# Turning the row maxima with two accumulating transposes, and moving the value bias into the output bias row

### What is the reference?

```python
Q = (query @ Wq.T + bq).reshape(B, SQ, H, Dh).transpose(0, 2, 1, 3)
K = (key_value @ Wk.T + bk).reshape(B, SKV, H, Dh).transpose(0, 2, 1, 3)
V = (key_value @ Wv.T + bv).reshape(B, SKV, H, Dh).transpose(0, 2, 1, 3)
scores = jnp.einsum('bhqd,bhkd->bhqk', Q, K) / scale
weights = jax.nn.softmax(scores, axis=-1)
attn = jnp.einsum('bhqk,bhkd->bhqd', weights, V)
attn = attn.transpose(0, 2, 1, 3).reshape(B, SQ, H * Dh)
return attn @ Wo.T + bo
```

### What was edited?

The tile of maxima is widened from 48 to 144 columns per buffer, zero but for the 16 columns of maxima at 112. Two products with the identity (32 columns to 32 output rows) become two transposes of 128 columns each that add up in the same bank, so that the maxima arrive in the same rows as before. `add_bias` and its tile `aT1` go, and `out_product` reads the normalised values `au` as they are. Ahead of the expert network TensorE multiplies the value bias by the output weights, and VectorE adds the resulting row to the output bias row in `rows1`, which GpSimd later adds to the residual. Some tiles move to other allocation scopes.

```diff
--- before.py
+++ after.py
@@ -48,6 +48,7 @@
 ROWS = TERMS * HD
 SHIFT = 2
 TURNED = SHIFT * H
+MAX_AT = 128 - H
 Q_HIGH, Q_LOW = NR - 1, 0
 AHEAD = 3
 VW = NKT * D
@@ -154,11 +155,11 @@
     bitsf = sb(root, "bitsf", [128, NBITS])
     step_f = sb(root, "step_f", [128, ROUNDS, CANDS])
     step_i = sb(root, "step_i", [128, ROUNDS, CANDS], I32)
-    token5 = sb(root, "token5", [SQ, BE, 2 + NR], BF16)
     pos1 = sb(root, "pos1", [SQ, BE])
     ctx_all = sb(root, "ctx_all", [128, B, VW])
     ctx_of = lambda b: ctx_all[:, b, 0:KC * SK].rearrange("p (k c) -> p k c", k=KC)
     early = ExitStack()
+    token5 = sb(early, "token5", [SQ, BE, 2 + NR], BF16)
     wk1 = sb(early, "wk1", [128, KC, D])
     we = sb(early, "we", [128, 2, 2 * FC * D])
     we1 = we[:, :, 0:KC * F0].rearrange("p s (k f) -> p s k f", k=KC)
@@ -1000,6 +1001,7 @@
     outs_done = sem(ctx, "outs_done")
     added = sem(ctx, "added", 32)
     found_all = Chain(ctx, nc, "found_all", 3)
+    out_bias_done = sem(root, "out_bias_done")
     B_F, B_IDX, B_RT, B_OUT = [0, 1, 2, 3], 4, 5, [6, 7]
 
     @block.sync
@@ -1127,6 +1129,8 @@
 
         for s in range(2):
             find(0, s)
+        dve.tensor_tensor(rows1[0:SQ, 0:D], rows1[0:SQ, 0:D], banks[B_IDX][0:SQ, 128:128 + D], ALU.add)\
+            .then_inc(out_bias_done.sem, 1)
         for s in range(2):
             keep(0, s, True)
             find(1, s)
@@ -1194,6 +1198,9 @@
                                     start=(f == 0), stop=(f == FC - 1))
             ins.then_inc(fc2_ps.sem, 1)
 
+        for m in range(KC):
+            pe.matmul(banks[B_IDX][0:SQ, 128:128 + D], bv1[:, m:m + 1].broadcast_to([128, SQ]), wo1[:, m],
+                            start=(m == 0), stop=(m == KC - 1))
         pe.wait_ge(parts_done.sem, 4)
         find(0, 0)
         value(pe, 3, range(NKT), 0)
@@ -1228,6 +1235,8 @@
     mv = sb(root, "mv", [SQ, B, 2])
     ve = sb(root, "ve", [SQ, B])
     rs = sb(root, "rs", [SQ, B])
+    lower = sb(root, "lower", [128, 1])
+    own = sb(root, "own", [128, H], BF16)
     ctx, normal_ctx = ExitStack(), ExitStack()
     qp = sb(normal_ctx, "qp", [128, PAIRS, KC, NR, 2 * SQ], BF16)
     xn = sb(normal_ctx, "xn", [SQ, 2, 2, D])
@@ -1290,15 +1299,12 @@
     tile_sum = sb(ctx, "tile_sum", [KT, KC, HC * SQ])
     half_sum = sb(ctx, "half_sum", [KT, KC, HC * SQ])
     probs = sb(ctx, "probs", [KT, KC, NKT, HC * SQ])
-    mx = sb(ctx, "mx", [SQ, 2, 3 * H])
+    mx = sb(ctx, "mx", [SQ, 2, 128 + H])
     high = sb(ctx, "high", [128, SQ], BF16)
     shift = sb(ctx, "shift", [128, SQ], BF16)
-    lower = sb(ctx, "lower", [128, 1])
-    own = sb(ctx, "own", [128, H], BF16)
     first_exp = sb(ctx, "first_exp", [1, 1])
     rsum = sb(ctx, "rsum", [128, KC, SQ])
     au = sb(ctx, "au", [128, KC, SQ])
-    aT1 = sb(ctx, "aT1", [128, KC, SQ])
     xb1 = sb(ctx, "xb1", [SQ, 2, D])
 
     w_in = sem(root, "w_in", 16)
@@ -1333,7 +1339,6 @@
     sums_ps = sem(ctx, "sums_ps")
     rsum_done = sem(ctx, "rsum_done")
     au_done = sem(ctx, "au_done")
-    aT1_done = sem(ctx, "aT1_done")
     wo1_ps = sem(ctx, "wo1_ps")
     x3_done = sem(ctx, "x3_done")
     xb1_done = sem(ctx, "xb1_done")
@@ -1751,6 +1756,8 @@
 
             if b >= 2:
                 pool.wait_ge(x3_done.sem, x3_done.at(b - 2))
+            elif b == 0:
+                pool.wait_ge(out_bias_done.sem, out_bias_done.at(0))
             pool.tensor_tensor(xb1[:, b % 2], x_all[:, b], rows1[0:SQ, 0:D], ALU.add).then_inc(xb1_done.sem, 1)
 
         def add_tiles(n):
@@ -1844,15 +1851,6 @@
                 act.activation(qpk[ROWS:, n % AHEAD, heads], spread(shift[ROWS:], 1, count), ACT.Copy)\
                     .then_inc(spread_done.sem, 1)
 
-        def add_bias(n):
-
-            act.wait_ge(au_done.sem, au_done.at(n))
-            if n:
-                act.wait_ge(wo1_ps.sem, wo1_ps.at(n - 1))
-            for m in range(KC):
-                ins = act.activation(aT1[:, m], au[:, m], ACT.Identity, bias=bv1[:, m:m + 1])
-            ins.then_inc(aT1_done.sem, 1)
-
         def step(n):
             for u in range(UNITS):
                 m, t, g = unit(u)
@@ -1863,8 +1861,6 @@
                 act.activation(probs[:, m, t, g * HU * SQ:(g + 1) * HU * SQ],
                                banks[B_ST[u % 3]][0:KT, 0:HU * SQ], ACT.Exp, scale=SCALE)\
                     .then_inc(exp1_done.sem, 1)
-                if u == 5 and n:
-                    add_bias(n - 1)
                 if u == 2 and n >= SPLIT_FROM:
                     if n == SPLIT_FROM:
                         act.wait_ge(w_in.sem, w_in.at(WEIGHT_PARTS, 0))
@@ -1889,7 +1885,6 @@
             step(n)
         relu(act, 0, 0)
         relu(act, 0, 1)
-        add_bias(B - 1)
         relu(act, 0, 2)
         relu(act, 0, 3)
 
@@ -1953,7 +1948,7 @@
             if j == 0 and n == 0:
                 dve.wait_ge(lower_done.sem, lower_done.at(1))
             first = B_S[j % 2]
-            dve.tensor_reduce(mx[:, n % 2, H + 2 * j:H + 2 * j + 2], psum[0:SQ, first:first + 2, 0:SK], AX.X, ALU.max)\
+            dve.tensor_reduce(mx[:, n % 2, MAX_AT + 2 * j:MAX_AT + 2 * j + 2], psum[0:SQ, first:first + 2, 0:SK], AX.X, ALU.max)\
                 .then_inc(max_done.sem, 1)
 
         def shifts(n):
@@ -1980,7 +1975,7 @@
 
         def normalise(n):
             if n:
-                dve.wait_ge(aT1_done.sem, aT1_done.at(n - 1))
+                dve.wait_ge(wo1_ps.sem, wo1_ps.at(n - 1))
             dve.wait_ge(rsum_done.sem, rsum_done.at(n))
             dve.wait_ge(pv_ps.sem, pv_ps.at(n))
             dve.tensor_tensor(au[:], pv, rsum[:], ALU.mult).then_inc(au_done.sem, 1)
@@ -2127,8 +2122,8 @@
             if n:
                 pe.wait_ge(exp1_done.sem, exp1_done.at(n - 1, UNITS - 2))
             for r in range(SHIFT):
-                ins = pe.matmul(turned, mx[:, n % 2, (1 - r) * H:(3 - r) * H], ident[0:SQ, 0:SQ], start=(r == 0),
-                                stop=(r == SHIFT - 1), tile_position=(0, ROWS))
+                ins = pe.matmul(banks[B_ST[0]][:, 0:SQ], mx[:, n % 2, (1 - r) * H:(1 - r) * H + 128],
+                                ident[0:SQ, 0:SQ], start=(r == 0), stop=(r == SHIFT - 1), is_transpose=True)
             ins.then_inc(turn_ps.sem, 1)
 
         def transposed_scores(n, u):
@@ -2177,10 +2172,10 @@
                 ins.then_inc(sums_ps.sem, 1)
 
         def out_product(n):
-            pe.wait_ge(aT1_done.sem, aT1_done.at(n))
+            pe.wait_ge(au_done.sem, au_done.at(n))
             for half in range(2):
                 for m in range(KC):
-                    ins = pe.matmul(product_of(n)[:, half], aT1[:, m], wo1[:, m, half * 128:(half + 1) * 128],
+                    ins = pe.matmul(product_of(n)[:, half], au[:, m], wo1[:, m, half * 128:(half + 1) * 128],
                                     start=(m == 0), stop=(m == KC - 1))
             ins.then_inc(wo1_ps.sem, 1)
 
```

### What did one profiled run look like?

The page is one execution under the profiler, slowest core; times in us unless marked ns, Lnnn a source line. Parts: engine busy times, 40 slices in busy tenths (PEclk is TensorE's granted clock), DMA queues, the critical chain, the costliest instruction groups (busy, mean ns, idle before and its releaser), DMA issues.

```text
span 744.9 us, 16708 instructions
## 1 busy us (share of the span) xinstructions
PE 695.1 (93%) x6469; PEld 577.0 (77%) x6469; DVE 501.1 (67%) x1262; ACT 337.6 (45%) x691; POOL 294.8 (40%) x224
## 2 busy tenths in 40 slices
PE   5899999989999999999998999999988899999998
PEld 4678788865578899888785676666766787899998
DVE  4788888887862244301667878788888767767465
ACT  2122222237844122212766777778787452332323
POOL 2333333428851333323435778787868000000000
PEclk9999999999999999999998999999999999999999
DMA  9979000006867956541463887777670000000000
GB/s 287 358 237 53 26 26 26 26 25 172 208 154 155 249 163 211 167 138 19 107 150 71 152 168 163 163 163 140 149 143 3 2 1 14 1 26 1 26 13 27
DMA packets 65611, 81.55 MB, mean 109 GB/s; under 512 B 32018, under 2 KB 55154, under 8 KB 64226
## 3 DMA queue, kind: packets, MB, share of 16 engines
q1 hardware_dynamic: 62434, 72.68, 41.4%
q0 software_dynamic: 2816, 3.67, 2.6%
q10 hardware_dynamic: 288, 4.19, 1.3%
HBM read 60.45 MB, written 19.31 MB: 107 GB/s over the span
## 4 chain that ended last, share of the span: by engine, by line
PE 65%; DVE 18%; DMA 6%; issue 4%; ACT 4%; POOL 2%; SPq 0%; DVEq 0%; POOLq 0%; ACTq 0%
PE psum L1192 7%; PE psum L1177 7%; PE psum L855 6%; PE psum L2461 6%; DVE mx L1956 5%; PE psum L2160 5%; PE psum L1623 5%; DMA kparts_d<-kp 4%; PE psum L345 3%; PE psum L2121 3%; DVE rsum L1979 3%; PE psum L2183 2%; PE psum L887 2%; PE psum L1631 2%; PE psum L1644 2%
## 5 line engine op out<-in xcount | busy, mean ns | idle before, releaser
L1956 DVE TENSOR_REDUCE mx<-psum 112x2 f32<-112x750 f32 x128 | 113.5, 926 | 13.6 <-PE psum L2121 13.0
L1863 ACT ACTIVATE probs<-psum 125x448 f32<-125x448 f32 x192 | 91.1, 545 | 27.3 <-PE psum L2147 27.2
L855 PE MATMUL psum<-w_parts,c_parts 128*125 128x512 f32 x288 | 74.8, 412 | 9.6 <-DVE w_parts L623 7.9
L1761 POOL TENSOR_TENSOR half_sum<-probs 125x896 f32<-125x896 f32 x30 | 62.7, 2090 | 37.4 <-ACT probs L1863 37.4
L855 PEld LDWEIGHTS psum<-w_parts,c_parts 128*125 128x125 f32 x288 | 54.1, 192 | 24.0 <-DVE w_parts L623 7.9
L2121 PE MATMUL psum<-kpk,qpk 96*128 96x375 bf16 x256 | 61.5, 332 | 8.9 <-DVE mx L1956 8.8
L2147 PEld LDWEIGHTS psum<-qpk,kpk 128*128 128x128 bf16 x768 | 47.5, 100 | 25.7 <-issue 12.5
L2147 PE MATMUL psum<-qpk,kpk 128*128 128x112 bf16 x768 | 61.7, 217 | 5.3 <-ACT probs L1863 3.5
L1767 POOL TENSOR_TENSOR tile_sum<-half_sum,probs 125x896 f32<-125x896 f32 x30 | 62.5, 2085 | 2.4
L1465 ACT ACTIVATE ctx_all<-psum,cols 128x448 f32<-128x448 f32 (+1 forms) x40 | 22.4, 561 | 82.2 <-PE psum L1631 82.2
L1033 ACT ACTIVATE hT<-psum,b 128x224 f32<-128x224 f32 x64 | 25.2, 444 | 73.4 <-PE psum L1177 73.4
(11 more groups left out here) (237 smaller groups left out, 1479.9 us busy)
## 6 DMA issues: line engine op xcount, KB each, us to landing
we<-in_we SPq DMA_DIRECT2D x6, 2048.0 KB, 8.6
kparts_d<-kp SPq DMA_DIRECT2D x16, 562.5 KB, 5.3
kpk<-kparts_d SPq DMA_DIRECT2D x16, 562.5 KB, 6.3
ctx_all<-in_ctxT SPq DMA_DIRECT2D x16, 375.0 KB, 3.9
kpk<-kparts_d SPq DMA_DIRECT2D x16, 375.0 KB, 7.2
we<-in_we ACTq DMA_DIRECT2D x2, 2048.0 KB, 15.6
kpk<-kparts_d SPq DMA_DIRECT2D x16, 187.5 KB, 4.0
qparts_d<-qp SPq DMA_DIRECT2D x16, 168.0 KB, 3.5
```

Of the source, the lines that this page charges most:

```text
L855: ins = pe.matmul(banks[B_KV[t]][0:KT, :], parts_of[:, x, k, t * KT:(t + 1) * KT], w_parts[:, k, w], start=(k == 0 and (x, w) == SPLIT[0]) ...
L1761: pool.tensor_tensor(half_sum[:, m], probs[:, m, 0], probs[:, m, 1], ALU.add)\
L1863: act.activation(probs[:, m, t, g * HU * SQ:(g + 1) * HU * SQ], banks[B_ST[u % 3]][0:KT, 0:HU * SQ], ACT.Exp, scale=SCALE)\
L1956: dve.tensor_reduce(mx[:, n % 2, H + 2 * j:H + 2 * j + 2], psum[0:SQ, first:first + 2, 0:SK], AX.X, ALU.max)\
```

### How fast was the old version?

| what | value |
|---|---|
| time, median of 3 runs | 744.39 us (744.32 to 747.69) |
| the profiled execution: its time | 746.67 us |
| its span in the trace | 744.9 us |
| TensorE busy | 695.1 us (93%) |
| VectorE busy | 501.1 us (67%) |
| ScalarE busy | 337.6 us (45%) |
| GpSimd busy | 294.8 us (40%) |
| mean granted TensorE clock | 0.991 of full speed |

### Did it help?

Run time went down by 0.57%.

The changed kernel takes 742.36 us, the median of 20 runs (739.66 to 746.32), beside 747.18 us of the kernel before, also of 20 runs (742.98 to 751.25). The ratio is 0.9943, with a 95% interval of 0.9928 to 0.9957: 4.3 us faster, between 3.2 and 5.4 us. The kernel before was slower in these 20 runs than in the three that the page before was taken with (744.39 us), so the saving has to be read from the ratio, not from 744.39 less 742.36. The profiled execution of the changed kernel took 744.70 us, with a span of 742.9 us against 744.9 us.

The account below looks back on a forecast made before the run. VectorE's maxima and TensorE together were taken to set a middle step's order. 744.4 - 1.0 (turn) - 1.2 (last step) + 0.3 (new product) = 742.5 us, 8 times in 10 between 740.7 and 744.4 us.

Parts of the forecast that it names:

- the wait ahead of the scores: Steps' turn: loads 0.13 us shorter, but scores also wait for the residual add; 0.07 us in 14 steps, 1.0 us gained.
- The last step: Last attention step: the output product stands 1.45 us behind ScalarE's bias pass; dropping the pass gains 1.2 us.
- The other steps' bias pass: Attention steps 1 to 14: a maximum, not ScalarE, releases the output product, so dropping the bias pass gains nothing.
- The product ahead of the expert network: Ahead of the expert network: new f32 products' loads, 0.83 us, partly fill 0.76 us of idle; costs 0.3 us (0.1 to 0.5).
- The way to the slow side: Turn in 14 steps: accumulating transposes load like f32 products, 0.83 us for 0.33 us; 749 us; slower by over 0.5%: 0.06.

### Why was the prediction right or wrong?

The forecast was 742.5 us, a little faster, by 1.9 us; measured were 742.36 us and a saving of 4.3 us (3.2 to 5.4). The direction is right. That the time agrees to 0.1 us is luck: the kernel before took 747.18 us in the comparison and not the 744.39 us that the forecast started from, and the saving itself was forecast at less than half. The ratio of 0.9943 lies just on the side of faster by over 0.5%, to which the forecast gave a chance of 0.16, and its interval (0.9928 to 0.9957) covers both sides. One term of the sum was mis-sized, and a gain of 0.2 us in one step was left out.

**The main cause: the turn of the maxima, in every step.** Two transposes take two weight loads (0.20 us), where two f32 products took four (0.33 us), and they stand on TensorE's path between the last maximum and the next scores. With the new turn and the bias pass still on ScalarE, a step took 11.56 us; with the old turn and no bias pass, 11.73 us, as before. With f32 products as wide as the transposes, four loads, it took 11.81 us. From the third turn to the fifteenth the changed kernel is 2.3 us shorter (139.00 against 141.33 us), and with the new turn alone the stretch is 2.1 us shorter (139.24 us); the other 0.2 us is the bias pass, below. So the turn is 2.1 of the 3.3 us that the stages account for.

**The failed step: the wait ahead of the scores.** The forecast saw 0.13 us of shorter loads, which was right, but held that the scores behind the turn wait for the residual add anyway, so that about 0.07 us a step would be left, 1.0 us in all and 1.8 us at most. That reading came from an idle 0.17 us ahead of the scores, which the profile puts down to the residual add. The add had ended 0.21 us earlier there (489.50 and 489.71 us); in the changed kernel the scores start 0.05 us behind it (489.57 and 489.62 us), and the 0.17 us stands ahead of the turn instead, as it does with wide f32 products. It stands wherever TensorE goes from products in 32-column tiles to products over the full array. The old turn was in such a tile, so the gap came behind it; the new one is over the full array, so the gap comes ahead of it, where TensorE had stood idle 0.10 us before as well, until the last maximum was done (489.11 to 489.21). Nothing was swallowed: from the end of the weighing's loads to the start of the scores' it was 0.60 us before (489.11 to 489.71) and 0.43 us after (489.19 to 489.62), 0.17 us a step in place of 0.07. So the add did not hold the scores before the change; it left room, and the new turn took 0.17 us of it. Whether the add holds them now was not tested: they start 0.05 us behind it, as the old turn started 0.05 us behind the last maximum (489.16 and 489.21 us).

**The last step: right.** The forecast took 1.2 us, since there the output product stood 1.45 us behind ScalarE. Without the bias pass the stretch from the fifteenth turn to the last output product went from 37.4 to 36.0 us at a granted clock of 1.00, and with the pass left out for the last two sequences only, from 39.5 to 38.3 us at 0.91.

**The other steps' bias pass: right but for one step.** It was held to be off the path in steps 1 to 14. With the old turn an undisturbed step is 11.73 us with and without it, and so the tiles that moved to other scopes do not shorten it either. From the fourteenth turn to the fifteenth, where ScalarE has more to do, the pass did cost 0.2 us: 11.93 us with it and 11.73 us without it.

**The product ahead of the expert network: right.** 0.3 us was forecast, 0.33 us measured, and with the product left out the stretch is as long as before (4.90 us, against 5.22 us with it); most of its 0.82 us of loads fell into idle time.

**The way to the slow side** supposed that an accumulating transpose takes four loads like an f32 product. It takes two; the four loads of the wide f32 products show what that would have cost: 0.52 us of loads and not the 0.83 us that was taken from the value products, and a step of 11.81 us, only 0.08 us more than before, since the gap between the tile shapes moved there too.

The sum of the stages is 2.3 + 1.3 - 0.3 = 3.3 us, at the low end of the measured 3.2 to 5.4 us. What stays open: in timings the turn alone gave 0.9975 (0.9958 to 0.9993), and the bias half (old turn, no bias pass) 0.9936 and 0.9973 in two sets, where its stages explain 1.2 us, about 0.9984, and 0.9941 with its bias row left out as well, where they explain about 0.998. The unchanged kernel beside itself gave 0.9989 (0.9966 to 1.0013). Part of the surplus is chance, as the two sets of one program show. Part may be the clock: the mean granted clock of those three sets was 0.9927, 0.9927 and 0.9945, beside 0.9907, 0.9909 and 0.9909 of the kernel before; by an estimate from the runs within each set, 0.001 of clock goes with about 0.3 us, which would make 0.5 to 1.1 us. But two sets of the unchanged kernel stand at 0.9889 and 0.9920, so that the change raises the clock is not shown. The rest is open, and the ranking of the halves rests on stage lengths, not on those timings.

### What carries over to other kernels?

Try to turn small f32 blocks with transposes, not with products by the identity, even when two of them have to add up: one load each instead of two (0.20 us, in place of 0.33 us for the 32-column products and 0.52 us for products of the same 128 columns) was time on TensorE's path in every step here. An idle time named after the last semaphore need not be that wait; compare when the named releaser ended with when the engine started, and look whether the tile shape changes there. The next saving of this kind here would probably meet a true wait, since the scores now start 0.05 us behind the residual add. And compare the stages of two traces only at the same granted clock: a stretch of two steps seemed to gain 0.7 us at 0.86 and gained nothing at 1.00.

### What did the runs show of the hardware?

- The gap from 32-column tiles to the full array is 0.17 us in every trace, and it moves with the instruction that changes the shape. The way back has no one figure: 0.31 to 0.32 us stand ahead of the weighing behind the plain scores, and 0.09 us ahead of the sums behind the transposed scores.
- Two accumulating f32 transposes of 112 rows and 128 columns take two weight loads, 0.20 us; two f32 products of the same shape take four, 0.52 us.
- A part of the last step ran at 1.2 GHz in some executions and not in others (0.91 and 1.00 granted over it), in the changed and in the unchanged kernel alike; TensorE had waited 1.88 us for VectorE in the last step in the first trace of each kernel, with the clock falling behind it in one and not in the other. The stretch is 2.1 to 2.3 us longer at 0.91. The Trainium skill, TensorE: Matmul & The Clock Gate, Part 1, has the clock follow how busy the array has been; no run here shows what set the two cases apart.
- Two executions of one program differ by microseconds ahead of the expert network: its first product starts at 232.83 us in one trace of the kernel before and at 236.29 us in the other. A difference of 1 us between kernels shows in a stage's length, not in one total.
